# The order of TensorE's and VectorE's work at the seam to the last stage

### What does this kernel compute?

```python
def layer0(inlayer, inlayer2, adj_mat, W1, w2, b2, w3, b3):
    in_fts = jnp.einsum('ne,he->nh', inlayer2, W1)
    f1 = in_fts @ w2 + b2
    f2 = in_fts @ w3 + b3
    logits = adj_mat * (f1[:, None] + f2[None, :])
    bias_mat = -1000000000.0 * (1.0 - (adj_mat > 0).astype(jnp.float32))
    coefs = jax.nn.softmax(jax.nn.leaky_relu(logits, 0.01) + bias_mat, axis=1)
    return coefs @ inlayer

def layer1(x, mass, evals0, evals1, evecs, diffusion_time):      # evecs = adj
    x_spec = evecs.T @ (x * mass[:, None])
    e0 = jnp.exp(-evals0[:, None] * diffusion_time[0][None, :])
    e1 = jnp.exp(-evals1[:, None] * diffusion_time[1][None, :])
    diffusion_coefs = (e0[:, None, :] * e1[None, :, :]).reshape(V0 * V1, C)
    return evecs @ (diffusion_coefs * x_spec)

x = layernorm(x + layer0(x, ...))
x = layernorm(x + layer1(x, ...))       # the output
```

### What does the change do?

On TensorE, the order of the units of pairs 0 and 1 changes. Before: all first parts of pair 0, all first parts of pair 1, the wait for the last right sides, all late parts of pair 0, all late parts of pair 1. After: all first parts of pair 0, the first parts of units 0 and 1 of pair 1, the wait, all late parts of pair 0, the first parts of units 2 and 3 of pair 1, all late parts of pair 1. On VectorE, the first block of the last stage, `pair(1, 1)`, in which the edges and slabs of pair 2 alternate with the rows of pair 0, becomes `first_pair()`: the five steps of `edges` for pair 2, its four `slabs`, and then all ten steps of pair 0's `rows`. The instructions and their number stay the same.

```diff
--- before.py
+++ after.py
@@ -1309,6 +1309,15 @@
                     last = dve.scalar_tensor_tensor(nb3, mv3[:, :, 0], -1.0, rs3, ALU.mult, ALU.mult)
                 last.then_inc(fin3, 1)
 
+            def first_pair():
+
+                for step in range(ES):
+                    edges(2, 0, step)
+                for k in range(U):
+                    slabs(2, 0, k)
+                for step in range(FIN3):
+                    rows(0, 0, step)
+
             def pair(i, par, last=False):
 
                 for step in range(ES):
@@ -1323,7 +1332,7 @@
 
             dve.wait_ge(fin, FIN * T)
             dve.wait_ge(x1_ready, T)
-            pair(1, 1)
+            first_pair()
             with dve.Fori(1, NPAIR // 2 - 1) as q:
                 for par in range(2):
                     pair(2 * q + par, par)
@@ -1452,15 +1461,23 @@
 
             pe.wait_ge(z2_ready, NZ - LATE)
             pe.wait_ge(prod_ready, NS - 1)
-            for par in range(2):
-                for k in range(U):
-                    pe.wait_ge(slab_ready, U * par + k + 1)
-                    passed(pe, "pe")
-                    unit(par, k, False)
+
+            def most_of(par, k):
+                pe.wait_ge(slab_ready, U * par + k + 1)
+                passed(pe, "pe")
+                unit(par, k, False)
+
+            for k in range(U):
+                most_of(0, k)
+            for k in range(2):
+                most_of(1, k)
             pe.wait_ge(z2_ready, NZ)
-            for par in range(2):
-                for k in range(U):
-                    unit(par, k, True).then_inc(slab_used, 1)
+            for k in range(U):
+                unit(0, k, True).then_inc(slab_used, 1)
+            for k in range(2, U):
+                most_of(1, k)
+            for k in range(U):
+                unit(1, k, True).then_inc(slab_used, 1)
 
             def pair(i, par):
                 pe.wait_ge(fin3, FIN3 * i - 2 * FIN3 + 1)
```

### What does the profiler show before the change?

The page is one execution under the profiler, slowest core; times in us unless marked ns, Lnnn a source line. Parts: engine busy times, 40 slices in busy tenths (PEclk is TensorE's granted clock), DMA queues, the critical chain, the costliest instruction groups (busy, mean ns, idle before and its releaser), DMA issues. The chain is left out here.

```text
span 1831.6 us, 58437 instructions
## 1 busy us (share of the span) xinstructions
PE 1786.3 (98%) x22987; PEld 1665.9 (91%) x22987; DVE 1574.6 (86%) x2861; ACT 809.9 (44%) x1027; POOL 68.4 (4%) x142
## 2 busy tenths in 40 slices
PE   7599999999999999999999999999999999999998
PEld 3578888888888888888888999999999899999998
DVE  5999999999999999999997868688678788888885
ACT  0977776777777777777675111211111111111111
POOL 0000000100000000000000000000000000000000
PEclk9799999999999999999999999999999999999999
DMA  8699999999999999999997745355360122212210
GB/s 310 248 332 331 344 325 335 335 338 332 328 337 332 337 340 333 334 328 334 335 335 234 184 105 152 94 140 140 97 176 15 43 60 66 69 54 66 69 54 21
DMA packets 213252, 400.21 MB, mean 219 GB/s; under 512 B 12176, under 2 KB 159824, under 8 KB 180400
## 3 DMA queue, kind: packets, MB, share of 16 engines
q1 hardware_dynamic: 212880, 398.67, 64.8%
q0 software_dynamic: 160, 0.20, 0.1%
q10 hardware_dynamic: 128, 0.07, 0.0%
HBM read 356.85 MB, written 41.94 MB: 218 GB/s over the span
## 5 line engine op out<-in xcount | busy, mean ns | idle before, releaser
L1388 PE MATMUL bank<-z_region,misc 128*128 128x258 f16 x8192 | 914.9, 274 | 5.5 <-DVE misc L827 5.4
L1388 PEld LDWEIGHTS bank<-z_region,misc 128*128 128x128 fp8e4 x8192 | 802.8, 98 | 106.8 <-issue 4.2
L510 ACT ACTIVATE misc<-stage_region 128x2048 uint8<-128x2048 f32 x252 | 474.2, 1905 | 100.3 <-DVE misc L815 79.9
L792 DVE TENSOR_SCALAR misc<-f_region,nf 128x4096 uint8<-128x4096 f32 x128 | 300.6, 2349 | 0.0
L1429 PE MATMUL bank<-y_region,f_region 128*128 128x128 f16 x4096 | 229.2, 219 | 0.0
L1429 PEld LDWEIGHTS bank<-y_region,f_region 128*128 128x128 fp8e4 x4096 | 228.8, 98 | 0.0
L827 DVE TENSOR_SCALAR misc<-misc 128x512 uint32<-128x512 uint32 x448 | 178.7, 435 | 20.1 <-issue 12.7
L1447 PE MATMUL bank<-z_region,stage_region 128*128 128x128 f16 x2304 | 182.7, 220 | 4.4 <-DVE stage_region L1172 4.4
L1447 PE MATMUL bank<-z_region,f_region 128*128 128x128 f16 x2304 | 180.9, 219 | 0.0
L1447 PEld LDWEIGHTS bank<-z_region,stage_region 128*128 128x128 fp8e4 x2304 | 143.8, 99 | 4.6 <-issue 4.6
L1447 PEld LDWEIGHTS bank<-z_region,f_region 128*128 128x128 fp8e4 x2304 | 142.1, 98 | 0.0
(11 more groups left out here) (129 smaller groups left out, 1631.0 us busy)
## 6 DMA issues: line engine op xcount, KB each, us to landing
stage_region<-in_adj SPq DMA_DIRECT2D x256, 1024.0 KB, 7.3
stage_region<-aq_d SPq DMA_DIRECT2D x48, 1024.0 KB, 7.8
aq_d<-misc SPq DMA_DIRECT2D x64, 256.0 KB, 3.9
lt_d<-misc SPq DMA_DIRECT2D x64, 256.0 KB, 7.7
z_region<-in_in2T SPq DMA_DIRECT2D x8, 1024.0 KB, 16.0
misc<-lt_d SPq DMA_DIRECT2D x64, 128.0 KB, 2.2
misc<-lt_d SPq DMA_DIRECT2D x32, 256.0 KB, 3.1
y_region<-in_x SPq DMA_DIRECT2D x4, 1024.0 KB, 17.5
```

Of the source, the lines that this page charges most:

```text
L510: act.activation(a[:, SLOT[k], :], stage[:, k, :], ACT.Copy, scale=float(3 << 2 * k)).then_inc(a_ready, 1)
L792: dve.tensor_scalar(c, f2row[:, 2 * j * UW:2 * (j + 1) * UW], nf1[:, bass.ds(r, 1)], 1.0, ALU.is_gt, ALU.add).then_inc(c_step, 1)
L1388: last = pe.matmul(acc(par, m), m_8[:, m, k % 2, i // HL, :, i % HL], z[:, t, m, 0:Z], start=(t == 0), stop=(t == T - 1))
```

### What were the times without the change?

| | |
|---|---|
| median of three runs | 1832.0 us (1831.98 to 1832.92) |
| the profiled execution's own time | 1833.65 us |
| its span in the profile | 1831.6 us |
| mean granted TensorE clock | 0.989 |
| busy: TensorE matmul / weight load | 1786.3 us (98%) / 1665.9 us (91%) |
| busy: VectorE | 1574.6 us (86%) |
| busy: ScalarE | 809.9 us (44%) |
| busy: GpSimd | 68.4 us (4%) |

### Did it help?

The edit hardly moved the run time (-0.34%).

| | before | after |
|---|---|---|
| median | 1833.09 us (1831.98 to 1834.21, 6 runs) | 1826.37 us (1825.64 to 1827.4, 6 runs) |
| ratio | | 0.9966, 95% interval 0.9956 to 0.9976 |
| span of the profiled execution | 1831.6 us | 1825.4 us |
| mean granted TensorE clock | 0.989 | 0.991 |
| TensorE matmul busy | 1786.3 us | 1785.4 us |

The account below looks back on a forecast made before the run. The prediction took the last stage to be bound by TensorE, with one wait at the seam. Removing 4.6 us of gap and 2.5 us of low clock, 7.1 us, from 1832.0 gave 1824.9 us, between 1823.8 and 1827.0.

Parts of the forecast that it names:

- TensorE sets the pace of the last stage and stood still once, 4.6 us ahead of pair 2: Last stage: TensorE starts a matmul every 55.6 ns and has one wait, at the seam, from about 1441.1 to 1445.71.
- The wait came from pair 0's late products, which stood too late in TensorE's order: Seam: VectorE's first row sum needs pair 0's late products; moving 5.3 us of pair 1's units behind them starts them at 1432.2.
- VectorE's new order: VectorE at the seam: pair 2's slabs stand from about 1434.8 to 1438, more than 2 us before TensorE comes at 1441.1.
- The low clock behind the gap costs 2.5 us on top: Behind the gap, 1446 to 1452: granted clock 0.58 of full, a loss of 0.42 x 6 = 2.5 us.
- Nothing is added at pair 3: Pair 3's slabs come by about 1449 for a need at 1453.6, despite pair 0's remaining rows, about 4 us in a row.
- The sum: Whole kernel: 4.6 us of gap and 2.5 us of low clock, 7.1 us saved, nothing added: 1832.0 - 7.1 = 1824.9 us.

### Why was the prediction right?

The prediction was 1824.9 us, between 1823.8 and 1827.0, with 0.93 on faster by over 0.2%; measured were 1826.37 us against 1833.09 before. Its steps were these.

- **TensorE sets the pace of the last stage and stood still once, 4.6 us ahead of pair 2.** Right. In the trace of the changed kernel pair 2 starts with no idle time before it, and no other wait has come up in the stage: it takes 399.54 us from its first group of 20 matmuls to its last group, where it took 406.70.
- **The wait came from pair 0's late products, which stood too late in TensorE's order.** Right, and this is the main cause. Counted from the last stage's first group of 20 matmuls, these products start after 15.63 us in the new order, where they started after 21.00 us, 5.37 us earlier (5.3 were forecast). With TensorE's order changed alone the kernel took 1826.05 us (0.9963 of before), as fast as with the whole change, and its stage took the same 399.54 us. With VectorE's order changed alone it took 1829.05 us (0.998): TensorE stood still for 2.1 us all the same, now for pair 0's first row sum, which frees the banks, as that sum stood behind four slabs and those behind the late products.
- **VectorE's new order.** The prediction counted the seam with both halves of the change and didn't ask what each does alone. VectorE's half adds nothing to the gain (the stage is 399.54 us long with it and without); it widens a margin. With TensorE's half alone the first slab of pair 2 was ready 0.9 us before TensorE came for it (1439.09 against 1439.99 us in that trace). With both, the last thing that TensorE needs is ready 2.7 us before (the row sum ends at 1439.35, pair 2 starts at 1442.03).
- **The low clock behind the gap costs 2.5 us on top.** Right. In the trace of the kernel before the granted clock was 0.58 from 1446 to 1452 us, 1.00 in that of the changed kernel. When the gap of the kernel before was filled with 80 spare matmuls, pair 2 started as late as before (29.17 us into the stage against 29.18) but at full clock, and the stage became 2.56 us shorter. The median of that kernel fell by 1.7 us (ratio 0.9991, 0.9982 to 1.0).
- **Nothing is added at pair 3.** Right. In the changed kernel pair 0's row work in one piece took 1442.83 - 1438.67 = 4.2 us, and the first row sum of pair 1 came at 1444.24, 2.2 us after pair 1's last matmuls; pair 3's first slab was ready at 1449.86, and TensorE needed it only at about 1442.03 + 224 x 0.0556 = 1454.5, when it was through with pair 2's 224 matmuls. No wait follows.
- **The sum.** 7.1 us were forecast; the last stage became 406.70 - 399.54 = 7.16 us shorter (4.61 of gap, 2.55 of low clock). The medians differ by 6.7 us, with an interval of 4.4 to 8.1 us, so they agree with 7.1 but don't show it more closely. The time came out 1.5 us above the one forecast. Of this, 1.1 us is the start: the forecast took off from a median of 1832.0 us over three runs of the kernel before, and over six it was 1833.09. The other 0.4 us is the difference between 7.1 and 6.7. Single executions differ in the earlier stages, which the change doesn't touch: in the six traces of this case the last stage's first group of 20 matmuls begins between 1415.42 and 1417.47 us. That this scatter made the 0.4 us isn't shown.

The way back to the old time shows the same cause: when a wait on TensorE of 4.9 us was put into the changed kernel at the seam, with nothing else altered, it took 1832.71 us (0.9998 of before).

The Trainium skill, page "TensorE: Matmul & The Clock Gate", section "Wait — 56ns, not 53.3ns?", gives 106.7 ns from start to start for matmuls of 128 columns at 1.2 GHz, and 55.6 ns at 2.4 GHz. The traces agree: groups of four matmuls follow each other by 0.43 us (107 ns each) at the granted clock of 0.50 behind the gap, that is 1.2 GHz, and 48/864 us = 55.6 ns apart at 1.00, that is 2.4 GHz.

Left open: in the eleven runs with VectorE's order alone, the times lie from 1827.59 to 1830.32 us, six at 1829.05 or above and five at 1828.92 or below. It could be that the clock fell behind the wait of 2.1 us in some executions and not in others. The one profiled, at 1830.01 us, had the low clock, and there is no trace of a faster one. The mean granted clocks fit (0.992 to 0.994 in the five faster runs, 0.990 to 0.992 in the others) but don't settle it: 3.4 us at half clock are only 0.001 of the mean.

### What carries over to other kernels?

Where one engine sets the pace, look for its one wait at a seam between stages and follow it back: here to a few late products of the first unit of work, which stood behind a block of products that nobody was waiting for. Moving 5.3 us of such work behind the ones that release the next unit cost nothing here and removed the wait. Price a wait of TensorE with the granted clock of the windows behind it (4.6 us idle cost 7.2 us here), and when two engines are reordered at once, count each half alone: one of them may only be a margin.

### What did the runs show of the hardware?

The clock's loss behind a wait is neither fixed nor in proportion to the wait. In one execution each, it was 2.55 us behind 4.61 us (the kernel before), 1.93 us behind 4.87 us (the changed kernel with a wait put in at the seam) and still 1.62 us behind 2.09 us (VectorE's order changed alone). In the last case the clock was granted in full until pair 2 had started again, and fell only behind that. The lines are the start of pair 2 and windows (us; PE, PEld, DVE, ACT, POOL busy (instructions); PEclk; DMA share; GB/s) from the trace of VectorE's order changed alone:

```profile
1442.98 0.38 PE L1456 MATMUL bank<-z_region,stage_region 128*128 128x128 f16 x4 [1.93 <-DVE parts L1282]
...
1442.00:1443.00 1.00, 0.01 (x1) 0.05 (x2) 0.97 (x4) 0.00 (x0) 0.00 (x0) 1.00 0.00 0
1443.00:1444.00 1.00, 1.00 (x13) 1.00 (x14) 0.90 (x4) 0.00 (x0) 0.00 (x0) 0.67 0.00 0
1444.00:1445.00 1.00, 1.00 (x13) 1.00 (x11) 0.93 (x4) 0.00 (x0) 0.00 (x0) 0.50 0.00 0
1445.00:1446.00 1.00, 1.00 (x12) 1.00 (x11) 0.42 (x4) 0.29 (x1) 0.00 (x0) 0.50 0.00 0
1446.00:1447.00 1.00, 1.00 (x14) 1.00 (x12) 0.70 (x3) 0.76 (x2) 0.00 (x0) 0.62 0.00 0
1447.00:1448.00 1.00, 1.00 (x22) 1.00 (x19) 1.00 (x3) 0.60 (x3) 0.00 (x0) 1.00 0.00 0
```

The full rate until 1443, half of it from 1444, the full rate again from 1447: the matmuls paid for a wait that was already over.

What the matmuls paid in these three traces is the part of the low clock that came after they had started again. In the two other cases the clock fell while TensorE still waited. The first window is from the trace of the kernel before, the second from that of the changed kernel with the wait put in:

```profile
1444.00:1445.00 1.00, 0.00 (x0) 0.00 (x0) 0.97 (x4) 0.00 (x0) 0.00 (x0) 0.63 0.00 0
```

```profile
1443.00:1444.00 1.00, 0.00 (x0) 0.00 (x0) 1.00 (x4) 0.37 (x2) 0.00 (x0) 0.67 0.00 0
```

The clock stood at 1.00 or at 0.50 in all of these stretches, so the means tell when it changed. It fell at about 1444.3 in the kernel before and at about 1443.3 in the other, and the means from 1446 to 1452, 0.58 and 0.65, put the rise at about 1451.0 and 1450.2. Pair 2 started at 1445.71 and at 1446.06, so its matmuls ran at the low clock for 5.3 and for 4.1 us; with VectorE's order changed alone it was 3.4 us. At the low clock a matmul started every 107 ns in place of 55.6 ns, so about 0.48 of that time was lost. This gives an estimate of 2.5, 2.0 and 1.6 us, against the 2.55, 1.93 and 1.62 us above. The wait of 4.87 us cost less clock than the one of 4.61 us because 2.7 us of its low clock passed while TensorE stood still anyway, against 1.4 us.
